# A cross-attention and MoE layer on eight cores: seven changes of order between the queries and fc1

## The edit

It keeps all instructions and their operands and changes where they stand, which bank some write, and so what they wait for. (1) Two of the four first row-maximum products that ride in the third query tile come at other places (1, 3, 6, 7 in place of 1, 3, 5, 7). (2) VectorE negates the maxima of group 0 ahead of the low part of the first query tile of group 1, as it does for the groups behind. (3) The first three score tiles use banks 0, 1, 7; the others alternate between 0 and 1 from there. (4) At the first tile of slot 6, TensorE does the pv step of slot 5 before the score step. (5) At a score step GpSimd makes the low part of the probabilities before that of the weight unit. (6) VectorE weighs slot 4 in three pieces between the first low parts of slot 6, where it weighed all of it ahead of them. (7) fc1 takes the low products of five chunks, not three, ahead of the next transposes.

```diff
--- before.py
+++ after.py
@@ -70,7 +70,7 @@
 RING = 4
 HELD = {"o": 5, "down": 4}
 PRING = 6
-LO_EARLY = 3
+LO_EARLY = 5
 WARM = 9
 FILL = {"value_hi": 5, "value_lo": 4, "chunk_1": 5}
 TRING = 4
@@ -98,10 +98,8 @@
         for kt in range(KT):
             if i % 2 and n == KV - 1 and kt == KT - 1:
                 s += [("maxT", n)]
-            if i < SLOTS:
-                s += [("score", i, kt)]
-            if i:
-                s += [("pv", i - 1, kt)]
+            pair = ([("score", i, kt)] if i < SLOTS else []) + ([("pv", i - 1, kt)] if i else [])
+            s += pair[::-1] if (i, kt) == (SLOTS - 2, 0) else pair
             if i < SLOTS and n < KV:
                 if n < KV - 1 or i % 2 == 0:
                     s += [("max", n, i % 2 * 2 + kt // 2, kt % 2)]
@@ -135,7 +133,7 @@
 
 STEPS = steps_main()
 
-RIDERS = {("vB", 0): {4: ("ln1T", 1, 0), 6: ("ln1T", 1, 1)}, ("q", 0, 2): {2 * n + 1: ("max", 0, n // 2, n % 2) for n in range(4)},
+RIDERS = {("vB", 0): {4: ("ln1T", 1, 0), 6: ("ln1T", 1, 1)}, ("q", 0, 2): {kc: ("max", 0, n // 2, n % 2) for n, kc in enumerate((1, 3, 6, 7))},
           ("q", 1, 0): {min(2 * n + 2, KC - 1): ("max", 0, 2 + n // 2, n % 2) for n in range(4)}, ("q", 1, 1): {2: ("maxT", 0)}}
 
 
@@ -176,7 +174,11 @@
                     s.remove(part)
                 at = s.index(("maxT", i // 2 + 1)) + 1
                 s[at:at] = parts[1:]
-    for n in range(1, KV - 1):
+    i = SLOTS - 4
+    for j in range(HT):
+        s.remove(("weigh", i, j))
+        s.insert(s.index(("score", SLOTS - 2, j // 2)) + 1 + j % 2, ("weigh", i, j))
+    for n in range(KV - 1):
 
         s.remove(("maxT", n))
         s.insert(s.index(("q", n + 1, 0)), ("maxT", n))
@@ -212,6 +214,8 @@
             kind, lane = "late up", (6, 7, 0, 1)
         if kind == "score" and j[1] >= SLOTS - 2:
             kind, lane = "late score", (3, 4, 0, 1, 0, 1, 5, 0)
+        if j in EARLY_SCORES:
+            kind, lane = "early score", (0, 1, 7)
         n = turn.get(kind, 0)
         turn[kind] = n + 1
         b = lane[n % len(lane)]
@@ -220,6 +224,7 @@
     return plan
 
 
+EARLY_SCORES = [("score", 0, kt) for kt in range(3)]
 BANK = bank_plan()
 
 LAST_O = ((SLOTS - 2, OT - HT, 2), (SLOTS - 1, OT - 1, 1))
@@ -805,7 +810,7 @@
             for u in range(U_Q, U_Q + RING - 1):
                 split_w(u)
             for s in READ_STEPS:
-                for u in SPLITS.get(s, ()):
+                for u in SPLITS.get(s, ()) if s[0] != "score" else ():
                     split_w(u)
                 if s[0] == "osplit" and s[1] < KV - 1:
 
@@ -818,6 +823,8 @@
 
                     when_read(pool, s)
                     lo(p_lo[:, k % PRING, :], t32[:, k % TRING, :], p_hi[:, k % PRING, :]).then_inc(p_ready, 1)
+                for u in SPLITS.get(s, ()) if s[0] == "score" else ():
+                    split_w(u)
                 if s[0] == "downL" and s[2] == 1:
 
                     tt = s[1]
```

## What the kernel has to compute

```python
# per batch element: x, ctx [256, 1024] float32
xn = layernorm(x)
q = xn @ Wq.T                      # 16 heads of 96, in 4 groups of 4
k, v = concat([ctx, xn]) @ Wk.T, concat([ctx, xn]) @ Wv.T   # 512 keys, 4 kv heads
attn = softmax(q @ k.T / sqrt(96)) @ v
x = x + tanh(g_xattn) * (attn @ Wo.T)

h = layernorm(x)
routing = sum(top_k(h @ gate_w, 2))          # per token
shared = relu(h @ up_w) ** 2 @ down_w        # 2048 wide
routed = ((h @ fc1_w) @ expert_w * routing) @ fc2_w   # 512 wide
x = x + tanh(g_ffn) * (layernorm(shared + routed) * ln_gamma + ln_beta)
```

## Where the time went without the edit

| | |
|---|---|
| median of 3 runs | 294.54 us (294.12 to 296.24) |
| the profiled execution's own time | 294.31 us |
| its span, slowest core | 292.5 us (cores 290.2 to 292.5 us) |
| TensorE matmul busy | 282.9 us, 97% of the span |
| GpSimd / VectorE / ScalarE busy | 202.0 / 181.7 / 173.6 us |
| granted TensorE clock, mean of a core | 0.992 to 0.996 |

### Profiler output for the unedited kernel

One profiled execution on the slowest core, in us unless ns is written; L12 is line 12 of the kernel. 1 busy time (PEld: TensorE's weight loads), 2 busy tenths in 40 slices (PEclk: granted clock), 3 DMA queues, 4 the chain that ended last, 5 costly groups with the idle time before them and its releaser, 6 DMA issues.

```text
span 292.5 us, 4295 instructions; the slowest of 8 cores (290.2 to 292.5 us)
## 1 busy us (share of the span) xinstructions
PE 282.9 (97%) x1535; PEld 243.2 (83%) x1535; DVE 181.7 (62%) x346; ACT 173.6 (59%) x288; POOL 202.0 (69%) x112
## 2 busy tenths in 40 slices
PE   8989999999999999999999999999999999999990
PEld 7979999988988988778888878888888888888980
DVE  5676663873665977876463640465765499931565
ACT  4547765477768778988692571656556944436300
POOL 0234095769778799983979415688998999999311
PEclk9999999999999999999999999999999999999996
DMA  6996046451041041252364899579796677665003
GB/s 159 315 319 219 3 101 177 159 144 45 29 143 48 27 143 56 94 197 89 84 203 145 185 296 289 164 170 301 208 252 209 191 213 214 222 208 190 0 34 111
DMA packets 15708, 46.48 MB, mean 159 GB/s; under 512 B 3015, under 2 KB 4295, under 8 KB 15687
## 3 DMA queue, kind: packets, MB, share of 16 engines
q1 hardware_dynamic: 15687, 46.21, 52.7%
HBM read 45.12 MB, written 1.08 MB: 158 GB/s over the span
## 4 chain that ended last, share of the span: by engine, by line
PE 83%; DMA 4%; POOL 4%; SPq 2%; DVE 2%; ACT 2%; issue 1%; DVEq 0%
PE bank L1173 15%; PE bank L1174 15%; PE bank L1175 15%; PE bank L1179 12%; PE bank L1180 6%; DMA kv_st<-in_w_kv 4%; PE bank L1212 2%; PE bank L1405 2%; PE bank L1419 2%; PE bank L1406 2%; PE bank L1407 2%; PE bank L1420 2%; PE bank L1421 2%; POOL p_lo L782 2%; POOL w_lo L782 2%; PE bank L1201 1%
## 5 line engine op out<-in xcount | busy, mean ns | idle before, releaser
L782 POOL TENSOR_TENSOR w_lo<-w_st,w_hi 128x1024 fp32r<-128x1024 f32 x55 | 132.7, 2428 | 47.5 <-ACT w_hi L580 47.4
L580 ACT ACTIVATE w_hi<-w_st 128x1024 fp32r<-128x1024 f32 x56 | 58.6, 1054 | 18.4 <-PE bank L1175 14.3
L1179 PE MATMUL bank<-x_parts,w_hi 128*128 128x512 f32 x128 | 45.3, 399 | 0.0
L1180 PE MATMUL bank<-x_parts,w_lo 128*128 128x256 f32 x128 | 35.9, 281 | 0.0
L782 POOL TENSOR_TENSOR p_lo<-t,p_hi 128x512 fp32r<-128x512 f32 x24 | 30.7, 1292 | 4.3 <-ACT p_hi L718 4.2
L1179 PEld LDWEIGHTS bank<-x_parts,w_hi 128*128 128x128 f32 x128 | 24.1, 188 | 6.0
L1173 PE MATMUL bank<-x_parts,w_hi 128*128 128x256 f32 x96 | 27.3, 285 | 0.0
L1174 PE MATMUL bank<-x_parts,w_hi 128*128 128x256 f32 x96 | 27.1, 282 | 0.0
L1175 PE MATMUL bank<-x_parts,w_lo 128*128 128x256 f32 x96 | 27.1, 282 | 0.0
L1016 DVE TENSOR_REDUCE row_max<-bank 128x1 f32<-128x512 f32 x32 | 21.5, 690 | 8.5 <-PE bank L1212 8.1
L1104 DVE TENSOR_REDUCE t<-bank 128x256 f32<-128x512 f32 x16 | 11.1, 692 | 22.7 <-PE bank L1180 22.6
(11 more groups left out here) (193 smaller groups left out, 710.1 us busy)
## 6 DMA issues: line engine op xcount, KB each, us to landing
w_st<-in_w_down SPq DMA_DIRECT2D x20, 512.0 KB, 4.4
w_st<-in_w_up SPq DMA_DIRECT2D x16, 512.0 KB, 5.3
w_st<-in_w_q SPq DMA_DIRECT2D x12, 512.0 KB, 4.6
w_st<-in_w_o SPq DMA_DIRECT2D x12, 512.0 KB, 3.6
gate_bc<-gate_dram SPq DMA_DIRECT2D x8, 512.0 KB, 8.4
w_st<-in_w_fc SPq DMA_DIRECT2D x4, 512.0 KB, 4.0
kv_st<-in_w_kv SPq DMA_DIRECT2D x4, 384.0 KB, 11.8
w_st<-in_w_kv SPq DMA_DIRECT2D x3, 384.0 KB, 7.1
```

The costliest lines, as they stand in the source:

```text
L580: copy = lambda o, i_: nc.scalar.activation(o, i_, ACT.Copy)
L782: return nc.gpsimd.tensor_tensor(out_, x32, hi.bitcast(F32), ALU.subtract)
L1179: mm(bank_.rearrange("p (a s) -> p a s", a=2), w, parts, start=first, stop=False)
L1180: return mm(bank_[:, 0:SEQ], wl, parts[:, 0, :], start=False, stop=final)
```

## Timing with the edit

Change in run time: -0.37%.

The changed kernel takes 293.86 us (median of 22 runs, 292.80 to 295.10) where the kernel before takes 294.83 us (median of 22 runs). One of those 22, at 328.85 us, was a slow run, and every ratio in this document compares fast runs alone. The ratio is 0.9963, with a 95% interval of 0.9953 to 0.9974: 0.37% faster, about 1.1 us (0.8 to 1.4).

The account below looks back on a forecast made before the run. TensorE was taken to bound the kernel: 1.9 us of listed stalls worth some 1.5, plus 0.3 at fc1, 1.8 at most, less 0.4 coming back, gives 1.4 us gained: 293.1 us expected, range 292.2 to 294.5.

Parts of the forecast that it names:

- The frame: From the queries to fc1 TensorE's matmuls run almost without gaps, so the change can give back only weight-load stalls.
- within 1%: Whole kernel: time within 1% of before, chance 0.93; faster by over 1% 0.04, slower by over 1% 0.03.
- fc1: Second eight transposes at fc1: two more low products ahead give ScalarE time for the normalised rows, 0.3 us gained.
- the listed stalls: Weight-load stalls between 50 and 128 us, 1.9 us in all, each with a counterpart in the change; worth some 1.5.
- what comes back: Taken off for losses elsewhere: 0.4 us, at the output product's bank and at two later weight lows.
- The price of a listed stall: From the 0.5 us stall on GpSimd's late low part: matmuls lose 0.39 for 0.5, about 0.8 of the length.
- the 0.3 us of negated maxima in the sum: Stall for the negated maxima, 0.3 us; its counterpart is slot 5's first pv tile ahead of the waiting score.
- the first output product (VectorE holding its banks): Weighing of slot 4 ends just when the output product wants its bank; part of the 0.4 us taken off.
- late weight lows: Two weight lows come one probability low later; part of the 0.4 us taken off.

## Review

### Why the prediction was right, and where steps of it missed

**Main cause.** The orders removed stalls of TensorE between the queries and fc1, where it sets the time. By the starts of the matmuls these were worth some 1.9 us; 0.9 us came back as two new waits, and 1.00 us reached the last matmul. Timed, the kernel went from 294.83 to 293.86 us, ratio 0.9963 (0.9953 to 0.9974). Over half came from two of the seven: with only the new place of one of the first row-maximum tiles (0.29 us) and the five low chunks ahead of fc1's second transposes (0.27 us), the matmuls ended 0.55 us sooner and the kernel took 0.9966 (0.9946 to 0.9987) of the time before. The other five brought 0.45 us together, because behind the stalls that they removed two other chains were due almost at once.

**The frame held, and the size in part by luck.** The forecast took TensorE's stalls as all that could be won, a fraction of a per cent: a gain of 1.4 us, 293.1 us as the likeliest time within 292.2 to 294.5. The chance was put on "within 1%", which is what happened. But of its terms only fc1 held. It overvalued the listed stalls by 0.4 us and what comes back was 0.5 us more than it took off; two gains that had no term in the sum, 0.5 us together, made good over half of that. The busy share of the matmuls could not have told this: it is 97% before and after. The Trainium skill, "Perfetto Trace Analysis", in the note ahead of its first section ("Sequencer Loop"), calls matmul busy time a bad metric for how close a kernel is to roofline, because matmuls are pipelined; this trace agrees as far as the 97% go.

**The price of a listed stall missed.** The forecast took a stall of the weight loads to cost the matmuls some 80% of its listed length, from the longest one, and so put 1.5 us on 1.9 us of them. These are the five waits of the kernel before (core 0; the brackets hold the listed length):

```profile
63.53 0.19 PEld L1405 LDWEIGHTS bank<-q_hi,k_hi 100*128 100x128 f32 x1 [0.45 <-ACT p_hi L718]
...
64.51 0.19 PEld L1405 LDWEIGHTS bank<-q_hi,k_hi 100*128 100x128 f32 x1 [0.21 <-ACT p_hi L718]
...
119.05 0.19 PEld L1405 LDWEIGHTS bank<-q_hi,k_hi 100*128 100x128 f32 x1 [0.34 <-DVE q_hi L1021]
...
124.34 0.19 PEld L1419 LDWEIGHTS bank<-p_hi,v_hi 128*128 128x128 f32 x1 [0.55 <-POOL p_lo L782]
...
125.97 0.19 PEld L1173 LDWEIGHTS bank<-w_hi,o_hi 128*128 128x128 f32 x1 [0.41 <-DVE p_lo L849]
```

By the starts of the matmuls they cost 0.29, 0.04, 0.17, 0.39 and 0.25 us, 1.14 in all. Each cost about 0.16 us less than its listed length, and so did the two new ones (0.57 for 0.73, 0.31 for 0.48). In these seven cases what is taken off is a fixed amount and not a share, so the short ones were worth far less than 80%.

**fc1 held.** Forecast 0.3 us, measured 0.27: the second set of eight transposes takes 1.04 us where it took 1.32.

**Two gains had no term.** The new place of a row-maximum tile inside a query tile gave 0.29 us, the largest share of a single order: before, this tile lost 0.18 us waiting to start and 0.09 behind it. And the first score of slot 0 lost 0.24 us in the kernel before (0.16 ahead of it and 0.08 behind), which the early negation removed; the 0.3 us of negated maxima in the sum were those of slot 6. So 1.14, 0.27, 0.29 and 0.24 make 1.94 us removed; less 0.57 and 0.31 that is 1.06, against 1.00 measured.

**What comes back missed.** The forecast took off 0.4 us for losses elsewhere, and looked for them at the first output product (VectorE holding its banks) and in late weight lows. Neither came in that size: the output product began 1.11 us sooner and its largest wait is 0.2 us. About 0.9 us came back in two places that the forecast had not looked at:

*Third score of slot 7, 0.57 us.* Its bank holds the sums and outputs of slot 5 until VectorE has weighed them, and that waits for ScalarE's reciprocal. ScalarE works without a pause before it, from the last score of slot 5 on (114.65 us of the changed kernel), so its time does not move with what TensorE wins in slot 6: counted from the first query product, the weighing ended 0.53 us sooner than before, which is what slot 0 had given, while the matmuls were 1.31 us ahead. In the kernel before, on core 0, the last piece of the weighing (first fence, VectorE) ended at 133.31 us and the score (second fence, TensorE) started at 133.65:

```profile
132.89 0.42 DVE L1062 SCALAR_TENSOR_TENSOR o<-bank,neg_inv 32x256 f32<-32x256 f32 x1
```

```profile
133.65 0.39 PE L1405 MATMUL bank<-q_hi,k_hi 100*128 100x512 f32 x1
```

There were 0.3 us of room, and the three orders around slot 6 (the pv step ahead of the score, GpSimd's low part of the probabilities ahead of that of the weights, the weighing of slot 4 in pieces) brought the matmuls 0.77 us forward. With these three taken back the matmuls were only 0.19 us later at slot 7's end, not 0.77. And moving one high part of 1.05 us on ScalarE from before that reciprocal to behind it removed the wait entirely: 0.53 us more at the last matmul, 0.9942 (0.9924 to 0.9960) of the time before. So ScalarE's chain set when VectorE's last stretch could begin; the 4.1 us that VectorE then needs (127.06 to 131.12 us in the changed kernel) are part of the same chain, and shortening them was not tried.

*Third row-maximum tile of slot 0, 0.31 us.* Its bank is read only after ScalarE's high part and VectorE's low part of the last query tile. With the negation put late again, the first score came 0.17 us later and slot 0 ended at the same time to 0.01 us. With the third score bank taken back, slot 0 was 0.10 us longer, where that bank's own wait had cost 0.29.

The Trainium skill, "Perfetto Trace Analysis", section "Optimizing Tensor Performance", advises that independent matmul groups rotate through different PSUM banks so that the emptying of one overlaps the next. The third score bank is that rule; here it was worth 0.10 us beside the early negation and 0.24 us without it (0.53 against 0.29 behind slot 0), since with both in place the row-maximum tile behind it waited for its own bank, which VectorE emptied late.

Not separated: how the 0.77 us before slot 7 divide among the three orders around slot 6. In the trace of before, the stalls they removed are 0.17 us at the first score of slot 6, 0.39 at the last pv tile of slot 5 and 0.25 at the output product.

### What to carry to other kernels

When one engine is almost never idle, price each stall from the starts of its matmuls and not from the listed wait of the weight load: here 1.96 us listed were 1.14 us lost. And the prices do not add: ask, for every stall removed, when the next release on the way is due (here 133.31 us for a start at 133.65), and cap the gain there. Look for the engine that runs without a pause ahead of that release, and move work on it from before to behind; one moved piece of 1.05 us gave 0.53 us here, nearly all of the 0.57 that had come back at that place. For gains below half a per cent, compare the starts of the same instructions across all cores from a common mark: the spans of the cores scattered by 2 us, these starts by 0.1.

### What the runs showed that was not expected

A stall costs something behind it as well: after a gap the first 128x512 matmul took 0.50 us, not 0.40, and the next started 0.34 us later, not 0.23. These 0.11 us stood behind the waits at 119.05, 124.34 and 125.97 us of the kernel before and at 131.18 of the changed one (core 0), whether the gap itself had lost 0.06 us (119.05) or 0.46 (131.18), and 0.08 behind the one at 62.10. Gap and extra together still came to about 0.16 us less than the listed wait of the weight load, for all seven waits of the two kernels that are priced above; each stood behind a 512-column matmul. Behind a 256-column one it was otherwise: at the first score of slot 0 before (start 61.41) the listed wait is 0.18 us and the matmuls lost 0.24.
